# Relu-squared attention in a four-layer kernel: pair 3's square moved to ScalarE, the factor's steps moved, the values scaled in four parts

### What is the reference?

```python
queries, keys, values = (l2norm(queries), l2norm(keys), l2norm(values))
sim = jnp.einsum('bhid,bhjd->bhij', queries, keys)
attn = jnp.square(jax.nn.relu(sim))
aggr = jnp.einsum('bhij,bhjd->bhid', attn, values)
out = tanh_norm(aggr) * jnp.tanh(jax.nn.silu(gates))
...
return out @ Wout
```

### Which lines change?

Pair 3 is squared by ScalarE and pair 5 by VectorE (it was the other way round). VectorE squares by reading relu's SBUF buffer twice in place of PSUM times SBUF, and the scores wait only for relu to have read the bank, no longer for VectorE's square. The transpose of the factor moves from slot 1 to slot 2, behind the last value projection; its copy on ScalarE goes behind the value squares of slot 2, and its first spread goes behind the aggregation of slot 3. The value projections 2 and 3 swap banks. The first term of keys and queries is cast in slot 4 in place of slot 5, ahead of the third gate tanh. GpSimd scales the values in four instructions of a quarter each.

```diff
--- before.py
+++ after.py
@@ -344,7 +344,7 @@
         G_BANK = (0, 0, 1, 1)
         FT_BANK = (1, 0)
         F_BANK = ((1, 0), (0, 0))
-        SQUARED_BY = ("dve", "act", "pool", "dve", "dve", "act", "dve", "dve")
+        SQUARED_BY = ("dve", "act", "pool", "act", "dve", "dve", "dve", "dve")
         SQUARE_DONE = {"dve": "attn_made", "act": "attn_made_act", "pool": "attn_made_pool"}
 
         def squared(q, g):
@@ -684,7 +684,9 @@
                         hold(s["inv_made"], front.n)
                         hold(s["v_copied"], 4 * front.n)
                         vv = v[front.p][:].rearrange("q j (h d) -> q (j h) d", d=DV)
-                        pool.tensor_tensor(vv, vv, inv3[:, 4 * HEADS:].unsqueeze(2).to_broadcast([P, 2 * HEADS, DV]), ALU.mult).then_inc(s["v_made"], 1)
+                        for part in range(4):
+                            some = vv[:, HALF * part:HALF * part + HALF, :]
+                            pool.tensor_tensor(some, some, inv3[:, 4 * HEADS + HALF * part:4 * HEADS + HALF * part + HALF].unsqueeze(2).to_broadcast([P, HALF, DV]), ALU.mult).then_inc(s["v_made"], 1)
                     if fetch and g == 5:
                         hold(s["var3"], fetch.n)
                         n = chain.step(pool.tensor_scalar(veps3[:], meanvar3[:, :, 1], 1.0, LN_EPS, ALU.mult, ALU.add))
@@ -935,22 +937,22 @@
                     if tail and g == 1:
                         take_aggregate(tail, 1)
                     if tail and g == 2:
-                        take_factor(tail, 0)
                         square_aggregate(tail, 1)
                     if front and g == 2:
                         for h in range(2):
                             act.wait_ge(s["v_copied"], 4 * (front.n - 1) + h + 3)
                             square_of(front, 4 + h, v[front.p][:, 1, 512 * h:512 * h + 512])
+                    if tail and g == 2:
+                        take_factor(tail, 0)
                     if front and g == 3:
                         unit_tanh(front, 0)
                         unit_tanh(front, 1)
                     if front and g == 4:
                         gate_tanh(front, 0)
-                        unit_tanh(front, 2)
-                    if front and g == 5:
                         wait(act, s["terms_ps"], 4 * (front.n - 1))
                         act.wait_ge(s["qk_scaled"], front.n)
                         act.activation(terms[:, :, :, 0, :].rearrange("q j h d -> q (j h) d"), qk[:].rearrange("q j h d -> q (j h) d"), ACT.Copy).then_inc(s["high_made"], 1)
+                        unit_tanh(front, 2)
                     if tail and g == 5:
                         tanh_of_norm(tail, 1)
                     if att and g == 5:
@@ -1155,11 +1157,7 @@
 
             def scores(att, g):
 
-                before_it = PAIRS * (att.n - 1) + g - 1
-                wait(pe, s["relu_made"], before_it)
-                if SQUARED_BY[g - 2] == "dve":
-                    by = SQUARED_BY.count("dve")
-                    wait(pe, s["attn_made"], by * (att.n - 1) + SQUARED_BY[:g - 1].count("dve") if g >= 2 else by * (att.n - 2) + SQUARED_BY[:g + PAIRS - 1].count("dve"))
+                wait(pe, s["relu_made"], PAIRS * (att.n - 1) + g - 1)
                 if g == 0:
                     pe.wait_ge(s["qkT_act"], 2 * att.n)
                     pe.wait_ge(s["qkT_dve"], 2 * att.n)
@@ -1174,7 +1172,7 @@
                 if g % 4 == 0:
                     wait(pe, s["aggr_out"], 2 * (q.n - 1) + g // 4)
                 if g == 0:
-                    pe.wait_ge(s["v_made"], q.n)
+                    pe.wait_ge(s["v_made"], 4 * q.n)
                 pe.wait_ge(*squared(q, g))
                 for c in range(2):
                     for h in range(2):
@@ -1252,9 +1250,7 @@
                     if front and g == 0:
                         project_qk(front, 0)
                     if front and g == 2:
-                        project_v(front, 2, 0)
-                    if tail and g == 3:
-                        spread_factor(tail, 0, 0)
+                        project_v(front, 2, 1)
                     if end and g == 4:
                         b = fill(0, [(s["x3_made"], end.n)], [(s["o_made"], 2 * end.n)])
                         for j in range(2):
@@ -1271,6 +1267,8 @@
                         aggregate(tail, 6 + g)
                     if att and g >= 2:
                         aggregate(att, g - 2)
+                    if tail and g == 3:
+                        spread_factor(tail, 0, 0)
                     if front and g == 0:
                         project_qk(front, 1)
                     if end and g == 0:
@@ -1278,10 +1276,10 @@
                     if front and g == 1:
                         project_v(front, 0, 1)
                         project_v(front, 1, 0)
-                    if tail and g == 1:
+                    if front and g == 2:
+                        project_v(front, 3, 0)
+                    if tail and g == 2:
                         turn_factor(tail, 0)
-                    if front and g == 2:
-                        project_v(front, 3, 1)
                     if front and 2 <= g <= 5:
                         project_gate(front, g - 2)
                     if tail and g == 3:
@@ -1690,7 +1688,7 @@
 
                 dve.wait_ge(s["relu_made"], PAIRS * (q.n - 1) + g + 1)
                 r = attn[g % RING]
-                dve.tensor_tensor(r[:], psum[:, 2 * (g % 2):2 * (g % 2) + 2, :], r[:], ALU.mult).then_inc(s["attn_made"], 1)
+                dve.tensor_tensor(r[:], r[:], r[:], ALU.mult).then_inc(s["attn_made"], 1)
 
             def norm_of(q, hf):
                 wait(dve, s["o_len_made"], 2 * (q.n - 1) + hf)
@@ -1791,9 +1789,9 @@
                         take_v(front, 1, 0)
                         qk_sum(front, 1)
                     if front and g == 2:
-                        take_v(front, 2, 0)
+                        take_v(front, 2, 1)
                         v_sum(front, 0)
-                        take_v(front, 3, 1)
+                        take_v(front, 3, 0)
                         v_sum(front, 1)
                     if front and g == 3:
                         silu_unit(front, 0)
```

### What did one profiled run look like?

The page is one execution under the profiler, slowest core; times in us unless marked ns, Lnnn a source line. Parts: engine busy times, 40 slices in busy tenths (PEclk is TensorE's granted clock), DMA queues, the critical chain, the costliest instruction groups (busy, mean ns, idle before and its releaser), DMA issues. The chain is left out here.

```text
span 1816.5 us, 26759 instructions
## 1 busy us (share of the span) xinstructions
PE 1267.4 (70%) x8186; PEld 758.0 (42%) x8187; DVE 1097.8 (60%) x2712; ACT 756.0 (42%) x1237; POOL 898.0 (49%) x1119
## 2 busy tenths in 40 slices
PE   3434431536788888888788888558887888848885
PEld 1222221313355555555454455423443443426774
DVE  6787870156666666666566753157787777743222
ACT  1101100315555555555455555026666666622221
POOL 2355666543566666656566635432332333226554
PEclk8555555668788888878888977659999998978787
DMA  4000002600000000000000000120000000001110
GB/s 133 26 17 26 14 14 38 134 15 5 1 8 9 8 7 8 7 8 7 3 7 7 7 4 7 49 68 10 18 13 17 18 19 16 13 14 48 42 40 11
DMA packets 73600, 41.61 MB, mean 23 GB/s; under 512 B 23979, under 2 KB 68908, under 8 KB 73476
## 3 DMA queue, kind: packets, MB, share of 16 engines
q1 hardware_dynamic: 53044, 28.36, 5.7%
q0 software_dynamic: 20432, 11.70, 3.1%
HBM read 31.16 MB, written 23.87 MB: 30 GB/s over the span
## 5 line engine op out<-in xcount | busy, mean ns | idle before, releaser
L1873 DVE TENSOR_REDUCE terms<-psum 128x4 bf16<-128x1024 f32 x128 | 157.0, 1226 | 41.9 <-PE psum L1364 34.1
L1182 PE MATMUL psum<-attn,v 128*64 128x256 f32 x1024 | 164.9, 450 | 1.6 <-ACT aggT L899 1.6
L875 ACT ACTIVATE attn<-psum 128x1024 f32<-128x1024 f32 x128 | 130.5, 1019 | 83.8 <-PE psum L1169 83.5
L639 POOL TENSOR_TENSOR o_inv<-o_norm,minus_half 128x16 f32<-128x16 f32 x32 | 93.3, 2915 | 137.0 <-DVE o_norm L1698 137.0
L630 POOL DMA_INDIRECT yg<-ye_dram,routel x128 | 131.4, 1027 | 44.9 <-issue 39.2
L982 ACT ACTIVATE prob<-psum 128x512 f32<-128x512 f32 x256 | 138.6, 596 | 35.0 <-PE psum L1328 34.4
L583 POOL DMA_INDIRECT xe_dram<-rows_out,route x128 | 131.9, 1030 | 39.7 <-issue 39.0
L722 POOL TENSOR_SCALAR veps<-meanvar 128x2 f32<-128x2 f32 x32 | 6.1, 191 | 278.9 <-DVE meanvar L1851 277.8
L1341 PE MATMUL psum<-prob,v 128*32 128x256 f32 x1024 | 141.8, 400 | 0.7 <-ACT pvT L987 0.4
L1198 PE MATMUL psum<-x3T,w_g 128*128 128x256 f32 x256 | 76.9, 427 | 35.0 <-DVE silu_g L1712 31.9
L1693 DVE TENSOR_TENSOR attn<-psum,attn 128x1024 f32<-128x1024 f32 x80 | 97.1, 1214 | 6.0 <-ACT attn L875 3.1
(11 more groups left out here) (307 smaller groups left out, 3027.3 us busy)
## 6 DMA issues: line engine op xcount, KB each, us to landing
x4n_dram<-x4n SPq DMA_DIRECT2D x16, 256.0 KB
w<-in_w POOLq DMA_DIRECT2D x48, 64.0 KB, 2.3
x_in<-in_x SPq DMA_DIRECT2D x8, 256.0 KB, 2.7
xe_dram<-zero_rows SPq DMA_DIRECT2D x8, 256.0 KB, 3.0
x_dram<-x1s SPq DMA_DIRECT2D x8, 256.0 KB, 2.4
xe_dram<-rows_out,route POOLq DMA_INDIRECT x128, 2.1
xe<-xe_dram SPq DMA_DIRECT2D x16, 128.0 KB, 2.5
ye_dram<-ye SPq DMA_DIRECT2D x16, 128.0 KB, 2.1
```

Source lines behind the costliest of these rows:

```text
L639: n = chain.step(pool.tensor_tensor(o_inv[:], o_norm[:], minus_half[:].rearrange("q (j h) -> q j h", j=2), ALU.pow))
L875: act.activation(r[:], psum[:, 2 * (g % 2):2 * (g % 2) + 2, :], ACT.Relu).then_inc(s["relu_made"], 1)
L1182: mm = pe.matmul(bank[4 + g % 4 // 2][DV * h:DV * h + DV, g % 2 * SEQ:(g % 2 + 1) * SEQ], v[q.p][:, c, head * DV:(head + 1) * DV], attn[g ...
L1873: dve.tensor_reduce(heads[:, :, jp, :], psum[:, 4:6, :].rearrange("q a (b k) -> q a b k", b=2), AX, ALU.max, negate=True).then_inc(s["max_ ...
```

### How fast was the old version?

| what | value |
|---|---|
| median of 3 runs | 1825.94 us (1817.69 to 1830.04) |
| profiled execution | 1818.18 us, span 1816.5 us |
| TensorE (PE) busy | 1267.4 us, 70% |
| VectorE (DVE) busy | 1097.8 us, 60% |
| GpSimd (POOL) busy | 898.0 us, 49% |
| ScalarE (ACT) busy | 756.0 us, 42% |
| TensorE's granted clock, whole span | 0.782 |

### Did it help?

The edit cost 0.79% of the run time.

| | before | after |
|---|---|---|
| median | 1832.24 us (20 runs) | 1842.86 us (20 runs) |
| ratio, 95% interval | 1 | 1.0079 (1.0056 to 1.0102) |
| span of the profiled execution | 1816.5 us | 1846.2 us |
| from the first to the last x3T copy, 15 turns | 685.8 us | 705.4 us |

The account below looks back on a forecast made before the run. The prediction took TensorE's order of work, with the waits inside it, to bound the attention turn. Gains of 1.4, 0.5 and 0.9 less 1.4 and 0.4 gave 1.0 us a turn: 1826 - 14 = 1812 us, range 1778 to 1840.

Parts of the forecast that it names:

- the scores' wait for VectorE's square goes away: Attention scores on TensorE: pair 3 on ScalarE and squares not reading PSUM remove this wait, 1.4 us a turn.
- the factor's move wins little: TensorE's 1.6 us wait for the factor: only about 0.5 us won, since the aggregation behind needs ScalarE's copy.
- the swapped banks of the value projections: First gate projection: it must wait for the later copy, adding 0.4 us a turn.
- ScalarE's queue in slot 3 holds TensorE up: Slot 3: a 1.06 us square ahead of the tanh and the factor's copy delay the silu, adding 1.4 us.
- the wait for the terms would shrink by 0.9 us: TensorE's 2.2 us wait: earlier casting and a square leaving VectorE's queue win perhaps 0.9 us a turn.
- the forecast's sum of 1.0 us won a turn: Whole attention turn: 1.4 + 0.5 + 0.9 - 1.4 - 0.4 = 1.0 us, some 14 us over the stage.
- the second SBUF operand costs near nothing: VectorE's squares reading SBUF twice: claimed to cost near nothing on TensorE's path.
- The four parts, called neutral in the forecast: GpSimd's scaling of the values in four parts: claimed to cost near nothing on TensorE's path.
- the clock: TensorE before 722 us: shorter gaps sparing a few microseconds of half clock could win tens of microseconds.
- The forecast's way to the slower side: TensorE bound by slot 3's silu every turn: 1.8 us added, 0.9 gained, 0.9 us more a turn, 1840 us.

### Why was the prediction wrong?

The main cause, as far as the runs settle it: two costs that the change brings into each turn of the attention. The first is ScalarE's square of pair 3, which goes ahead of the first gate tanh. This tanh starts 17.60 us into the turn in place of 15.95, VectorE's split of the key and query terms 34.52 in place of 32.88, and the turn takes 47.98 us in place of 46.56. (With pairs 3 and 5 back in the changed kernel the tanh started at 16.36, so most of its delay is this square.) The second is that VectorE's squares now read SBUF twice, so that they and GpSimd's SBUF work hold each other up: a square takes 1.33 us in place of 1.21. With the square put behind the tanh, and the squares read from PSUM again with the scores waiting for them, all else of the change kept, the split came at 31.41, the turn took 44.96 us, and the kernel ran at 0.9942 of the unchanged one (0.9907 to 0.9977), where the change runs at 1.0079 (1.0056 to 1.0102). These two costs thus make the whole loss and hide a gain of the rest. They do not add: with only the order put back the ratio was 1.0104 (1.0057 to 1.0151), with only the PSUM reads 1.0134 (1.0067 to 1.0201). That either is enough to keep the loss was measured. Why is open. What the traces show is that most of the difference is not a wait: from the change to the kernel with both put back, the stage fell by 43.4 us, 27.3 of them TensorE's busy time on the same matmuls, at a granted clock of 0.85 in place of 0.82.

Step by step:

- **Right: the scores' wait for VectorE's square goes away.** Forecast 1.4 us a turn, measured 1.36 before and none after. But it was the exchange of the pairs that removed it, not the reading of SBUF: with the squares back on PSUM and their wait restored, it did not return, and with the exchange alone in the unchanged kernel it was gone too.
- **Right in kind: the factor's move wins little.** The factor is a small tensor that scales the aggregate, and TensorE waited 1.6 us a turn for it. Forecast: of these some 0.5 us are won, less 0.4 for the swapped banks of the value projections. Measured: 1.63 us gone, 1.38 for ScalarE's aggregate copy and 0.58 for the value copy in its place, so a net loss of 0.33 us of waits a turn. With the factor's steps and the banks alone put back the ratio was 1.0118 (1.0055 to 1.0182), so they are not the cause by themselves.
- **Right in kind: ScalarE's queue in slot 3 holds TensorE up.** Forecast 1.4 us for the delayed tanh and 0.4 for the banks. The first tanh came 1.65 us later, the wait of TensorE for the silu behind it grew from 1.18 to 2.17 us a turn, and the wait of 0.58 for the value copy is the banks' part: 1.6 us against 1.8.
- **Wrong, and this is the step that turned the sign: the wait for the terms would shrink by 0.9 us.** It grew from 2.33 to 2.70 us, and with this term at its measured size the forecast's sum of 1.0 us won a turn becomes 0.3 us lost. The forecast counted on the terms being cast earlier and on a square leaving VectorE's queue ahead of the split. The cast did come earlier, and VectorE's own wait for it ahead of the split, 0.90 us a turn before, was gone. But the silus stand ahead of the split in that same queue, and the first of them came 1.63 us later and the third 2.47. The sum had charged that delay once, to TensorE in slot 3, and then counted a gain in a queue that started late by the same delay. With the square of pair 3 alone put behind the tanh, the split came 2.57 us sooner than in the change.
- **Wrong: the second SBUF operand costs near nothing.** A square took 1.33 us in the mean in place of 1.21. With GpSimd's scaling in one instruction it took 1.71 us, and the kernel ran at 1.0172. The four parts, called neutral in the forecast, keep this cost smaller. The Trainium skill, "SBUF — State Buffer", section "Who interferes with whom", says that a VectorE instruction with two SBUF inputs contends with a GpSimd instruction that reads SBUF, that their shared ports are an exclusive lock, and that the order of issue decides which of the two is held up. The trace of the kernel with the scaling in one instruction agrees: beside GpSimd's gate product, 2.35 us long, a square begun 0.13 us after it took 3.31 us and ended 1.09 us after it.
- **Not borne out: the clock.** The forecast hoped that shorter gaps would spare TensorE some of its half clock. The granted clock of the stage was 0.82 before and after (0.81 in the second trace of the unchanged kernel), and TensorE was busy for 566.1 us after the change, on the matmuls that took 552.9 and 560.3 us in the two traces of the unchanged kernel.
- **The forecast's way to the slower side** named the first of the two costs rightly: the silu's delay in full and no gain at the wait for the terms, for 1840 us. That its time came so close is luck. Without the 0.9 us at the terms, 1.4 + 0.5 = 1.9 us of gains remain in its own sum, and not the 0.9 that it states; against 1.8 us of added waits that is 0.1 us won a turn, or about 1824 us. (The forecast's main sum has a small slip too: 1.0 us over 15 turns is 15 us, not 14.) Its mechanism still deserved more weight: TensorE already sat idle behind the silu of slot 3, 1.19 us in the row shown, so each delay there was sure to count, and each gain elsewhere had a further condition.

**Where the 0.8% sits.** Of the 19.6 us by which the stage grew between the first traces of the two kernels, 6.4 us are idle time of TensorE and 13.2 us are longer busy time. Against the second trace of the unchanged kernel it is 10.6 and 5.8 of 16.3 us. Both traces have the stage longer by more than the 14.5 us that the ratio of 1.0079 makes of 1832 us. The layers around it vary by 10 us between two traces of the same kernel, so the profile does not fix the share of the two to better than that.

**Why undoing one cost gave nothing.** With only the order put back, the tanh was at 16.06 and the split at 31.95, both early, and the turn still took 47.82 us. Its wait for the terms was 3.59 us a turn (2.70 in the change), and the work between the first and the second copy of the turned terms took 9.6 us (7.9 in the change, 7.6 with both costs undone). In that part of a turn (34 to 44.5 us after its start, mean of 13 turns) TensorE was granted 0.59 of its clock, against 0.76 with both undone. Of the 40.2 us between these two kernels' stages, 31.3 are TensorE's busy time on the same matmuls. So the longer wait ahead of the dense work and the lower clock in it go together in these two kernels. The other traces do not bear that out as a rule: with the pairs exchanged back in the changed kernel the wait was 3.4 us a turn at a stage clock of 0.82, in the unchanged kernel 2.3 us at 0.82 and 0.81, and with both costs undone 2.75 us at 0.85. What gives the kernel with both undone its higher clock is open.

**What stays open.** The changed kernel with the pairs exchanged back ran at 1.0126 although its traced stage, 688.3 us, is that of the unchanged kernel; the exchange alone in the unchanged kernel ran at 1.0050 (1.0007 to 1.0092) with a stage of 685.4 us. In the kernel with both costs undone the stage is 27.0 us shorter than in the second trace of the unchanged kernel, but 0.58% of the time is only some 11 us. The rest is lost outside the stage: span less stage is 1160.5 us against 1141.0. Nearly all of that lies behind the last x3T copy, some 6 us in the attention's last turns and 13 behind them, where the code is the same. No run was made to tell whether this is chance or follows from the change in the stage. The first term's earlier cast was put back in no run; the kernel at 0.9942 has it, so it is not needed for the loss.

### What carries over to other kernels?

In a pipeline whose engines run fixed lists, an instruction moved between engines delays everything behind it in its new list: find the first item behind it for which the bounding engine already sits idle, and carry the delay on through every later queue before counting a gain there. Ask of every new SBUF operand on VectorE what GpSimd reads at that time, and if they must overlap, cut GpSimd's instruction into parts (a square took 1.33 us beside four parts and 1.71 beside one), or leave one operand in PSUM (1.22). Where several costs stand in one turn, undo them together as well as one by one: here each put back alone won nothing, and both together won 1.4%.

### What did the runs show of the hardware?

A VectorE product with both inputs in SBUF was held up until GpSimd's product was over: it took 2.15 us beside a scaling of 3.62 us, and 3.31 us beside a product of 2.35 us, where it takes 1.21 us by itself. With one input in PSUM all squares stayed at 1.2 us beside the same GpSimd work, and GpSimd's four parts, 5.0 us together in most turns of the changed kernel, took 4.0 us in most turns of the kernel that only has the squares from PSUM again.

TensorE's granted clock fell to half in the densest part of a turn: 0.50 over 16 us with the engine busy for 15.7 of them. It was granted in full up to 720 us and half from 721 on. Before that TensorE had stood idle for 1.3 us at the scores, worked for 3.1 us, and stood idle again for 2.7 us at the wait for the terms, in which the clock fell:

```profile
715.88 0.39 PE L1169 MATMUL psum<-qT,kT 64*128 64x256 f16 x4 [1.32 <-DVE attn L1693]
...
721.71 1.01 PE L1232 MATMUL psum<-ident,terms 128*128 128x128 f16 x8 [2.71 <-DVEq L1770]
```

In the middle of the stage the turns of the unchanged kernel alternate between 44.6 us, at a granted clock of 0.86, and 47.5 us, at 0.81, with about 236 matmuls in each, and they do so in two separate executions. The Trainium skill, "TensorE: Matmul & The Clock Gate", section "HAM oscillation — how this bites in real kernels", tells of a kernel whose waits for data bring the slow clock back in every round of its loop. By that the traces agree in kind: no turn of the unchanged kernel ran at the full clock throughout, and the granted clock of its single turns from 503 us on was 0.79 to 0.92.
